# Spectral convolution on one core: f4 scaled in place in PSUM, its two sums read there, and the last subtraction on GpSimd

## What was changed

ScalarE writes the scaled first filter back into the bank that it read, in place of the SBUF buffer f4, which goes away. VectorE's two sums read it from that bank. A bank is therefore free only when the low sum of its group has ended: TensorE waits for `sum_low_ready` in place of `f4_ready`, once for each group of two rows. The subtraction that writes f6 moves to GpSimd, which runs it for all 16 groups of an image before the f6lo subtractions that it had already. VectorE's order is now high sums of g, f2lo of g+2, low sums of g.

```diff
-        f4 = sb("f4", [L, FR, RPG, C], f32)
@@ TensorE, step 1
                 if g in S3_BEFORE_S1 and not first:
-                    pe.wait_ge(f4_ready, R * (b - 1) + S3_BEFORE_S1[g] + 1)
+                    pe.wait_ge(sum_low_ready, G2 * (b - 1) + S3_BEFORE_S1[g] // RPG + 1)
@@ TensorE, step 3
-                    elif r >= 4:
-                        pe.wait_ge(f4_ready, R * b + r - 3)
+                    elif r >= 4 and k == 0:
+                        pe.wait_ge(sum_low_ready, G2 * b + g - 1)
@@ ScalarE, from_step3
-                    nc.scalar.activation(f4[:, s, k, :], bank[:, 0:C], ACT.Copy, scale=vt[:, 0, 0, r:r + 1])
+                    nc.scalar.activation(bank[:, 0:C], bank[:, 0:C], ACT.Copy, scale=vt[:, 0, 0, r:r + 1])
@@ GpSimd
+            def subtract_under(b, g):
+                pool.wait_ge(sum_low_ready, G2 * b + g + 1)
+                nc.gpsimd.tensor_tensor(f6[:, :, g * RPG:(g + 1) * RPG].rearrange("i o k -> i k o"),
+                                        over[:, g % FR, :, :], under[:, g % FR, :, :],
+                                        ALU.subtract).then_inc(f6_ready, 1)
             def image(b, slot, last_pair, last):
+                for g in range(G2):
+                    subtract_under(b, g)
                 for g in range(G1):
@@ VectorE, add_high and add_low
-                    add = nc.vector.scalar_tensor_tensor(over[:, g % FR, k, :], f4[:, g % FR, k, :], vt[:, 1, 0, r:r + 1],
+                    add = nc.vector.scalar_tensor_tensor(over[:, g % FR, k, :], ps[:, S3[r % 4], 0:C], vt[:, 1, 0, r:r + 1],
                                                          over[:, g % FR, k, :], ALU.max, ALU.add)
...
-                    add = nc.vector.scalar_tensor_tensor(over[:, g % FR, k, :], f4[:, g % FR, k, :],
+                    add = nc.vector.scalar_tensor_tensor(over[:, g % FR, k, :], ps[:, S3[r % 4], 0:C],
                                                          neg_vt[:, 1, 0, r:r + 1], over[:, g % FR, k, :],
                                                          ALU.min, ALU.add)
@@ VectorE, image
-                for g in range(1, G2 + 1):
-                    if g >= 2:
-                        add_high(b, g - 2)
-                    if g < G2:
-                        f2_lo(b, g)
-                    if g >= 2:
-                        add_low(b, g - 2)
-                    if g >= 3:
-                        subtract_under(b, g - 3)
-                add_high(b, G2 - 1)
-                subtract_under(b, G2 - 2)
-                add_low(b, G2 - 1)
-                subtract_under(b, G2 - 1)
+                f2_lo(b, 1)
+                for g in range(G2):
+                    add_high(b, g)
+                    if g + 2 < G2:
+                        f2_lo(b, g + 2)
+                    add_low(b, g)
```

More of the change, by code:

```diff
@@ L461, in add_low @@
                 add.then_inc(sum_low_ready, 1)
[L463 to L468, removed]
             def f1_lo(b, g):
```

## What the kernel has to compute

```python
f1 = jnp.einsum('bchw,wk->bchk', x, H)
f2 = jnp.einsum('bchw,hk->bckw', f1, H)
f3 = v[:, None, None, :, :] * f2[None]
f4 = jnp.einsum('poc,pbchw->pbohw', W, f3)            # p = 2 filters, W is 256x256 each
f5 = jnp.sign(f4) * jnp.maximum(jnp.abs(f4) - T[:, None, None, :, :], 0.0)
f6 = f5.sum(axis=0)
f7 = jnp.einsum('bchw,wk->bchk', f6, H) / n
f8 = jnp.einsum('bchw,hk->bckw', f7, H) / n
return f8 + x
```

## The kernel as it stood

| what | value |
|---|---|
| time, median of 3 runs | 2805.83 us (2805.57 to 2807.76) |
| profiled execution: its time, its span | 2807.55 us, 2805.7 us |
| TensorE matmul (PE) busy | 2727.1 us, 97% |
| TensorE weight load (PEld) busy | 2213.7 us, 79% |
| VectorE (DVE) busy | 2563.2 us, 91% |
| ScalarE (ACT) busy | 2478.3 us, 88% |
| GpSimd (POOL) busy | 585.5 us, 21% |
| chain that ended last | PE 77%, DVE 11%, issue 6%, ACT 5% |

### Its profile

One profiled execution on the slowest core, in us unless ns is written; L12 is line 12 of the kernel. 1 busy time (PEld: TensorE's weight loads), 2 busy tenths in 40 slices (PEclk: granted clock), 3 DMA queues, 4 the chain that ended last, 5 costly groups with the idle time before them and its releaser, 6 DMA issues.

```text
span 2805.7 us, 58174 instructions
## 1 busy us (share of the span) xinstructions
PE 2727.1 (97%) x19465; PEld 2213.7 (79%) x19465; DVE 2563.2 (91%) x4516; ACT 2478.3 (88%) x5125; POOL 585.5 (21%) x516
## 2 busy tenths in 40 slices
PE   8999999999999999999999999999999999999998
PEld 7878878788787887878878788787887878877886
DVE  7989989899898998989989899898998989989998
ACT  7889988899898998889989899888998989989887
POOL 0222012220122211222112221022220222202222
PEclk9999999999999999999999999999999999999999
DMA  5431344313443134441344412344223442234422
GB/s 132 121 95 52 97 122 121 103 51 90 121 121 111 50 84 121 121 121 44 82 118 121 122 53 79 112 121 122 61 78 105 121 122 73 73 98 121 121 61 61
DMA packets 533972, 273.71 MB, mean 98 GB/s; under 512 B 8304, under 2 KB 533616, under 8 KB 533616
## 3 DMA queue, kind: packets, MB, share of 16 engines
q1 hardware_dynamic: 533616, 269.26, 35.1%
HBM read 135.00 MB, written 134.22 MB: 96 GB/s over the span
## 4 chain that ended last, share of the span: by engine, by line
PE 77%; DVE 11%; issue 6%; ACT 5%; DVEq 0%; DMA 0%; POOL 0%; SPq 0%; ACTq 0%
PE ps L258 16%; PE ps L259 15%; PE ps L263 15%; PE ps L237 8%; PE ps L277 7%; PE ps L224 6%; DVE f1lo L473 4%; PE ps L294 4%; PE ps L296 4%; PE ps L291 3%; ACT over L361 3%; DVE f L466 2%; ACT under L363 2%; DVE over L449 2%; DVE over L458 2%
## 5 line engine op out<-in xcount | busy, mean ns | idle before, releaser
L428 POOL TENSOR_TENSOR f6lo<-f,f6hi 128x512 f16<-128x512 f32 x512 | 585.3, 1163 | 2211.2 <-ACT f6hi L370 2210.8
L258 PE MATMUL ps<-wTlo,f2hi 128*128 128x512 f32 x2048 | 855.4, 418 | 0.0
L259 PE MATMUL ps<-wThi,f2hi 128*128 128x512 f32 x2048 | 815.5, 398 | 0.0
L263 PE MATMUL ps<-wThi,f2lo 128*128 128x512 f32 x2048 | 645.3, 396 | 0.0
L449 DVE SCALAR_TENSOR_TENSOR over<-f,vt,over 128x256 f32<-128x256 f32 x1024 | 451.3, 482 | 143.8 <-ACT under L363 140.7
L363 ACT ACTIVATE under<-ps,neg_vt 128x256 f32<-128x256 f32 x1024 | 579.0, 565 | 0.0
L361 ACT ACTIVATE over<-ps,neg_vt,vt 128x256 f32<-128x256 f32 x1024 | 572.6, 559 | 0.0
L466 DVE TENSOR_TENSOR f<-over,under 128x512 f32<-128x512 f32 x512 | 566.2, 1106 | 1.1
L360 ACT ACTIVATE f<-ps,vt 128x256 f32<-128x256 f32 x1024 | 487.0, 476 | 70.1 <-PE ps L263 43.6
L224 PEld LDWEIGHTS ps<-h,xs 128*128 128x128 f32 x4096 | 496.4, 192 | 25.0 <-issue 7.8
L224 PE MATMUL ps<-h,xs 128*128 128x128 f32 x4096 | 502.7, 276 | 7.4 <-DMA xs<-in_x_dram 5.6
(11 more groups left out here) (33 smaller groups left out, 3058.3 us busy)
## 6 DMA issues: line engine op xcount, KB each, us to landing
xs<-in_x_dram SPq DMA_DIRECT2D x256, 512.0 KB, 7.0
out_dram<-xs SPq DMA_DIRECT2D x256, 512.0 KB, 3.3
f<-in_W_dram SPq DMA_DIRECT2D x2, 256.0 KB, 3.4
h<-in_h_outer_dram SPq DMA_DIRECT2D x1, 64.0 KB, 1.8
ident<-in_eye_dram SPq DMA_DIRECT2D x1, 64.0 KB, 5.4
h<-in_h_inner_dram SPq DMA_DIRECT2D x1, 64.0 KB, 4.1
vt_nat<-in_v_dram SPq DMA_DIRECT2D x1, 32.0 KB, 3.4
vt_nat<-in_T_dram SPq DMA_DIRECT2D x1, 32.0 KB, 3.3
```

The lines of the kernel that those rows point to most:

```text
L258: nc.tensor.matmul(bank, f2hi[:, s, k, half, :], wTlo[:, half, :], start=(half == 0), stop=False)
L259: nc.tensor.matmul(bank, f2hi[:, s, k, half, :], wThi[:, half, :], start=False, stop=False)
L263: mm = nc.tensor.matmul(bank, f2lo[:, s, k, half, :], wThi[:, half, :], start=False, stop=(half == HALF - 1))
L428: nc.gpsimd.tensor_tensor(f6lo[:, g % F6R, :], f6[:, g * TPB * CA:(g + 1) * TPB * CA, :].rearrange("i o r -> i (o r)"), f6hi[:, g % F6R, : ...
```

## Expected

It took TensorE to set the pace, 3.31 us for a group of two rows. 45 us lost less 9 won back gave plus 36; with a little taken off, it forecast 2832 us, range 2795 to 2850.

## Measured

The kernel now needs 2.0% more time.

The kernel after took 2860.59 us (median of 4 runs, 2859.79 to 2862.85), the kernel before 2805.77 us beside it: ratio 1.0195, 95% interval 1.0177 to 1.0213. The change costs 54.8 us.

What follows compares the result with a forecast made beforehand.

Steps and rivals of the forecast that it cites:

- VectorE's subtraction: Channel matmuls: taking the 1.1 us subtraction off VectorE gives nothing, since TensorE sets the pace.
- a bank comes free 6.82 us after its group began: Channel matmuls: VectorE's sums and f2lo hold a bank until 6.82 us, 0.05 assumed for release; TensorE wants it at 6.62.
- the held banks: Channel matmuls: the longer hold on four banks costs 0.20 us for two groups, seven times an image, 32 images: 45 us.
- the hand-over: Change to the inverse transforms, where VectorE runs behind: at most 0.27 us an image comes back, about 9 us in all.
- some 10 us: Copy into PSUM and sums out of it: may be slightly shorter, so a little is taken off the plus 36 us.
- The rival: VectorE's sums: 0.41 us instead of 0.48 with a PSUM operand, TensorE never waits, about 2797 us; chance of faster 0.20.

## Looking back

### Why the prediction was wrong in size

The main cause of the slowdown is how long a PSUM bank is held. TensorE refills the bank of a row two groups later, 6.62 us after it began to fill it. Before, the bank was free when ScalarE's third read ended. With the change it is free only when VectorE has finished both sums, 6.81 us after the group began, since f2lo of a later group (0.60 us) stands between them. Each second group therefore finds its bank held. Exchanging the two waits of TensorE in the kernel before (for VectorE's low sums in place of ScalarE's third read), and nothing else, gave 2876.45 us against 2806.98 (ratio 1.0241, 1.0224 to 1.0258); putting f2lo behind the low sums in the kernel after, with all else kept, took it from 2860.6 to 2795.8 us.

**That VectorE's subtraction was not what TensorE waited for in the channel stretch: right.** VectorE lost 519 us of work, and the stretch did not gain from it.

**That a bank comes free 6.82 us after its group began, against 6.62 when TensorE wants it, counted from the engines' rows: right.** The trace after has 6.81 to 6.83 us from one even group to the next in the second image of the loop body. Of the 6.82, 0.05 us was assumed for the release; TensorE starts 0.05 to 0.09 us after the low sums have ended there. In the first image of the loop body, and in the last two groups of the second, it starts 0.13 us after them, and such a wait is 0.26 to 0.27 us and not 0.19. In the two images behind the loop it is 0.05 to 0.08 us throughout. What makes this difference was not found; it is there with the subtraction on either engine.

**That the held banks cost 0.20 us for two groups, seven times in each of 32 images, 45 us in all: wrong, the term was too small.** This is the step that failed. The channel stretches grew by 69.5 us over 31 images, and two things make the difference.

- The count left out the last group. It has no step-2 matmuls in front of it, so TensorE reaches it 0.43 us sooner than the others, 2.88 us after the group before it and not 3.31, and all of this turns into waiting: the kernel after has 3.30 us or more there. With 0.1 us more behind it that is 0.53 us an image, about 17 us in the kernel.
- The size of the wait held in every second image only. From group 1 to group 14 the kernel after takes 1.57 us longer than the kernel before in the second images of the loop body and 1.97 us in the first, where 1.4 were forecast: 54.5 us over 31 images.

The first groups after a turn of the loop took 2 us less than before. A loop that is short by 0.2 us in the steady part is short by more wherever TensorE has less work between two uses of a bank.

**That the hand-over can give back at most 0.27 us an image, since TensorE was busy 10.96 of 11.23 us: wrong.** It gave 0.57 (17.5 us over 31 images, where 9 were forecast for 32), which by luck made the error smaller. The bound was read from busy time, and a matmul's record overlaps its neighbours' (0.40 us long, issued every 0.23), so a short wait can hide under it. The wait stands in the weight loads' rows. Timeline of the kernel before:

```profile
1045.23 0.10 PEld L277 LDWEIGHTS ps<-h128h,f6hi 128*128 128x128 f16 x1 [0.23 <-DVE f1lo L473]
...
1047.47 0.69 DVE L480 TENSOR_TENSOR f7lo<-ps,f7hi 128x512 fp32r<-128x512 f32 x1
...
1047.50 0.48 PE L294 MATMUL ps<-f7hi,h32r 128*128 128x512 f32 x1
...
1048.22 0.19 PEld L296 LDWEIGHTS ps<-f7lo,h32r 128*128 128x128 f32 x1 [0.55 <-DVE f7lo L480]
```

and of the kernel after:

```profile
1067.15 0.68 DVE L481 TENSOR_TENSOR f7lo<-ps,f7hi 128x512 fp32r<-128x512 f32 x1
...
1067.54 0.48 PE L293 MATMUL ps<-f7hi,h32r 128*128 128x512 f32 x1
...
1067.88 0.19 PEld L295 LDWEIGHTS ps<-f7lo,h32r 128*128 128x128 f32 x1 [0.19 <-DVE f7lo L481]
```

The weight load came 0.72 us after the first matmul of this pair before, and 0.34 us after it now. The other 0.2 us lie between the start of step 1 and the first step-4 matmul, 8.24 us before and 8.04 now; before, that matmul's weight load waited 0.23 us for VectorE (the row of 1045.23). VectorE reaches both places earlier because it no longer has the last subtractions in front of them; with the subtraction put back on VectorE and all else kept, the gain was gone (1064.0 us between the channel stretches, as in the kernel before, against 1047.2). The Trainium skill, Perfetto Trace Analysis, section "Identifying the Most-Contended Engine", says that the busy share of matmuls is not a good measure of how close a kernel is to its limit, because the instructions are pipelined. The trace bears this out: the kernel after shows TensorE busy 53.71 of 54.08 us in a stretch that is 2.11 us longer than it need be.

**That some 10 us can be taken off because the copy into PSUM and the sums out of it may be shorter: wrong for the sums, and worth nothing for the copy.** The sums take 479 and 475 ns against 482 and 478. The copy takes 448 ns against 476, but the instruction behind it on ScalarE starts 0.37 us after it in both kernels. The Trainium skill, ScalarE: Activation LUTs, section "Step-by-step: what each stage is for", says that ScalarE reaches PSUM faster than SBUF; the 448 against 476 ns agree with it. The rival was that a sum with an operand in PSUM takes about 0.41 us (256 elements at about 1 ns each off the residual's 681 ns for 512; at exactly 1 ns that is 0.43), so that the bank comes free before TensorE wants it and the time is 2797 us. It fell with the 479 and 475 ns.

**The sum.** Forecast: 45 lost, 9 won back, 10 taken off, 2832 us, a loss of 26. Measured: 69.5 lost in the channel stretches, 17.5 won back between them, and about 3 more, of which 1.3 lie before the first and after the last channel stretch counted and 1.5 are the difference between the medians and the two profiled executions: 54.8. The wait in the channel stretch was the one that was forecast; its price and the bound on the hand-over were wrong, and the loss came out at twice the forecast.

### What to carry to other kernels

When a buffer's release moves from one engine's last read to another engine's later one, sum the new chain from the producer's start to the release, put everything that stands in the releasing engine's queue into it, and compare it with the time until that buffer's turn comes again. Do this for the steady groups and again for the first and last ones, where the producer may arrive sooner. If the sum is short by a little, look first at what can be taken out of the middle of the chain: here one VectorE instruction for each group, moved behind the two that release the bank, was worth 65 us. Idle time of the pacing engine is read from the distance between the starts of its instructions, not from its busy time.

### What the runs showed of the hardware that was not expected

VectorE's sums with two operands in SBUF and GpSimd's subtraction get in each other's way, and with one operand in PSUM they don't. With f4 in SBUF, the subtraction on GpSimd and the early release of the banks, the high sums took 867 ns each and the subtraction 1412; with f4 in PSUM and the late release they took 479 and 1302. The high sums meet the subtraction less in the second case, but where they do they keep their time within 8 ns: in the trace of the kernel after, the 448 that meet it take 484 ns on the mean and the 576 that don't 476. With f4 in SBUF and the early release, the 704 that meet it take 1046 ns and the others 475. In the timeline of the kernel after, the subtraction runs 0.34 us into this pair of high sums, which takes its usual 0.88 us:

```profile
923.50 1.31 POOL L427 TENSOR_TENSOR f<-over,under 128x512 f32<-128x512 f32 x1 [17.20 <-DVE over L466]
924.47 0.88 DVE L457 SCALAR_TENSOR_TENSOR over<-ps,vt,over 128x256 f32<-128x256 f32 x2 [1.05 <-ACT under L362]
```

With f4 in SBUF and the late release, 0.26 us beside the subtraction made a pair take 0.93 us. The Trainium skill, SBUF — State Buffer, section "Who interferes with whom", states that a VectorE instruction with two SBUF inputs contends with a GpSimd instruction that reads SBUF, and one with at most one SBUF input does not; the traces agree in both cases.

What this costs depends on when the two meet. Moving the subtraction to GpSimd with f4 left in SBUF and the early release of the banks took 2816.4 us (ratio 1.0033, 1.0021 to 1.0045). With f4 in SBUF and the late release, VectorE waits for ScalarE before its high sums (1.12 us in one group), most of the subtraction is over by then, the high sums take 494 ns on the mean, and the gain at the hand-over stays. With f4 in PSUM, the late release and the low sums ahead of f2lo, the kernel took 2795.8 us (ratio 0.9958, 0.9941 to 0.9975); there the subtraction runs beside f2lo and hardly meets a high sum. So it is not shown that f4 has to be in PSUM for this: the same order with f4 in SBUF and the early release was not run.
